# Moving the start addresses of weights and moving rows in SBUF in a mixture-of-experts convolution

**Profile.** The page is one execution under the profiler, slowest core; times in us unless marked ns, Lnnn a source line. Parts: engine busy times, 40 slices in busy tenths (PEclk is TensorE's granted clock), DMA queues, the critical chain, the costliest instruction groups (busy, mean ns, idle before and its releaser), DMA issues.

```text
span 2456.9 us, 27415 instructions
## 1 busy us (share of the span) xinstructions
PE 2443.2 (99%) x11368; PEld 2012.2 (82%) x11368; DVE 1372.8 (56%) x2637; ACT 462.6 (19%) x735; POOL 53.3 (2%) x36
## 2 busy tenths in 40 slices
PE   8999999999999999999999999999999999999999
PEld 6888888888888888888888888888888888888887
DVE  8755546455554656546555464555546465465443
ACT  3211111111211121111111121112111211111111
POOL 0000000000000000000000000000000000000000
PEclk9999999999999999999999999999999999999999
DMA  5222022211222113121220223112221131212210
GB/s 185 90 85 100 28 90 83 102 67 51 75 85 92 67 51 119 41 92 67 86 98 27 91 80 105 67 51 71 89 92 67 51 115 45 92 67 67 78 47 26
DMA packets 127516, 189.55 MB, mean 77 GB/s; under 512 B 16032, under 2 KB 80800, under 8 KB 127392
## 3 DMA queue, kind: packets, MB, share of 16 engines
q1 hardware_dynamic: 127392, 187.80, 22.3%
HBM read 146.03 MB, written 41.75 MB: 76 GB/s over the span
## 4 chain that ended last, share of the span: by engine, by line
PE 98%; DVE 1%; DMA 1%; ACT 0%; issue 0%; POOL 0%; SPq 0%; DVEq 0%; POOLq 0%
PE y_ps L473 16%; PE y_ps L474 16%; PE y_ps L475 16%; PE z_ps L454 16%; PE z_ps L455 16%; PE z_ps L456 16%; PE g_ps L313 1%; PE z_ps L431 0%; DMA rows<-rows_dram 0%; DMA x_raw<-in_x 0%; DMA rows_dram<-wrow 0%; PE z_ps L894 0%; POOL rstd L280 0%; DVE res L530 0%; DVE h_lo L512 0%
## 5 line engine op out<-in xcount | busy, mean ns | idle before, releaser
L501 DVE SCALAR_TENSOR_TENSOR hid<-z_ps,b_sb,rows 128x512 f32<-128x512 f32 x583 | 435.9, 748 | 871.7 <-PE z_ps L456 745.7
L508 ACT ACTIVATE h_hi<-hid 128x512 fp32r<-128x512 f32 x588 | 369.7, 631 | 1737.2 <-DVE hid L501 1731.7
L473 PE MATMUL y_ps<-h_lo,w_hi 128*128 128x512 f32 x1764 | 686.5, 389 | 0.6 <-DVE h_lo L512 0.6
L475 PE MATMUL y_ps<-h_hi,w_hi 128*128 128x512 f32 x1764 | 686.2, 389 | 0.0
L474 PE MATMUL y_ps<-h_hi,w_lo 128*128 128x512 f32 x1764 | 686.2, 389 | 0.0
L454 PE MATMUL z_ps<-x_lo,w_hi 128*128 128x512 f32 x1737 | 677.7, 390 | 0.0
L455 PE MATMUL z_ps<-x_hi,w_lo 128*128 128x512 f32 x1737 | 676.2, 389 | 0.0
L456 PE MATMUL z_ps<-x_hi,w_hi 128*128 128x512 f32 x1737 | 675.8, 389 | 0.0
L512 DVE SCALAR_TENSOR_TENSOR h_lo<-hid,h_hi 128x512 fp32r<-128x512 f32 x588 | 400.9, 682 | 2.9 <-ACT h_hi L508 2.7
L473 PEld LDWEIGHTS y_ps<-h_lo,w_hi 128*128 128x128 f32 x1764 | 331.1, 188 | 70.4 <-DVE h_lo L512 1.0
L475 PEld LDWEIGHTS y_ps<-h_hi,w_hi 128*128 128x128 f32 x1764 | 331.1, 188 | 68.9
(11 more groups left out here) (102 smaller groups left out, 322.8 us busy)
## 6 DMA issues: line engine op xcount, KB each, us to landing
rows<-rows_dram SPq DMA_DIRECT2D x48, 1280.0 KB, 8.1
x_raw<-in_x SPq DMA_DIRECT2D x62, 588.0 KB, 6.0
res<-in_x SPq DMA_DIRECT2D x18, 768.0 KB, 5.6
out<-res SPq DMA_DIRECT2D x17, 768.0 KB, 4.3
rows_dram<-w_in SPq DMA_DIRECT2D x30, 98.0 KB
w_in<-in_w SPq DMA_DIRECT2D x3, 576.0 KB, 10.6
res<-in_x SPq DMA_DIRECT2D x2, 744.0 KB, 6.6
out<-res SPq DMA_DIRECT2D x2, 744.0 KB, 4.0
```

What stands on the lines that cost most here:

```text
L473: nc.tensor.matmul(y, w2_hi[:, e, k, ms], h_lo[:, slot], start=first, stop=False)
L475: ins = nc.tensor.matmul(y, w2_hi[:, e, k, ms], h_hi[:, slot], start=False, stop=last)
L501: nc.vector.scalar_tensor_tensor(hid[:, q % HIDS], z_ps[:, q % ZB], b1_sb[:, e, k:k + 1], coef, ALU.add, ALU.mult).then_inc(scaled, 1)
L508: nc.scalar.activation(h_hi[:, q % RING], hid[:, q % HIDS], ACT.Relu).then_inc(hhi_ready, 1)
```

**Timings so far.**

| what | value |
|---|---|
| time, median of 2 runs | 2458.69 us (2458.55 to 2458.82) |
| span of the profiled execution | 2456.9 us |
| TensorE products busy | 2443.2 us, 99% |
| TensorE weight loads busy (they overlap the products) | 2012.2 us, 82% |
| VectorE busy | 1372.8 us, 56% |
| ScalarE busy | 462.6 us, 19% |
| granted TensorE clock, mean | 1.000 |
| HBM traffic | 76 GB/s over the span |

**Computes.**

```python
def moe(x, gate_w, gate_b, w1, b1, w2, b2):          # x: (32, 384, 28, 28), float32
    scores = softmax(x_flat @ gate_w + gate_b, -1)   # 4 experts
    top_v, top_i = top_k(scores, 2)
    top_w = softmax(top_v, -1)
    present = (top_i[:, :, None] == arange(4)[None, None, :]).any(0)
    coef = einsum('ke,kbhw->ebhw', present, wmap)    # wmap: top_w per rank and pixel
    hdn = relu(einsum('bchw,edc->ebdhw', x, w1) + b1[:, None, :, None, None])
    y = einsum('ebdhw,eod->ebohw', hdn, w2) + b2[:, None, :, None, None]
    return einsum('ebohw,ebhw->bohw', y, coef)

out = x + moe(group_norm(x, groups=32), ...)
```

**Patch.** No instruction is added, removed or reordered. The rows of h and x move into one tensor, h first, and x starts 8 bytes further. Each expert's four weight parts stand in one tensor, with 8 (for the last expert 24) bytes ahead of them, and some small tensors (`st`, `b1_sb`, `b2_sb`, `gw_in`, `stT`, `order`, `gb`) are placed between these. In a partition and modulo 512 bytes, the weights of experts 0 to 3 then start at -32, +256, -64 and -16 bytes from the rows of x, and at -24, +264, -56 and -8 bytes from the rows of h. Before, all these distances were 0. The places of the other tensors shift with it.

```diff
--- before.py
+++ after.py
@@ -28,6 +28,8 @@
 EARLY = 5
 WARM = 7
 SCAN_LINKS = 35
+ROW_SHIFT = 2
+SKEWS = (8, 8, 8, 24)
 
 
 def pieces(t):
@@ -85,19 +87,36 @@
         def sem(name):
             return ctx.enter_context(nc.semaphore(name))
 
-        x_hi = sb("x_hi", [P, 2, NJ, T], f32r)
-        x_lo = sb("x_lo", [P, 2, NJ, T], f32r)
-        h_hi = sb("h_hi", [P, RING, T], f32r)
-        h_lo = sb("h_lo", [P, RING, T], f32r)
-        w1_hi = sb("w1_hi", [P, E, NJ, HID], f32r)
-        w1_lo = sb("w1_lo", [P, E, NJ, HID], f32r)
-        w2_hi = sb("w2_hi", [P, E, NK, C], f32r)
-        w2_lo = sb("w2_lo", [P, E, NK, C], f32r)
-        gw_in = sb("gw_in", [P, NJ, E])
-        gw_pad = sb("gw_pad", [P, NJ, 32])
-        gb = sb("gb", [P, E])
+        h_x = sb("h_x", [P, 2 * RING * T + ROW_SHIFT + 4 * NJ * T], f32r)
+
+        def moving(at, ring):
+            return h_x[:, at:at + ring * T].rearrange("p (r t) -> p r t", t=T)
+
+        h_hi, h_lo = moving(0, RING), moving(RING * T, RING)
+        x_hi, x_lo = [moving(2 * RING * T + ROW_SHIFT + i * 2 * NJ * T, 2 * NJ).rearrange(
+            "p (h j) t -> p h j t", h=2) for i in range(2)]
+        st = sb("st", [P, 2, 32])
         b1_sb = sb("b1_sb", [P, E, NK])
         b2_sb = sb("b2_sb", [P, E, NJ])
+        gw_in = sb("gw_in", [P, NJ, E])
+
+        w1_hi, w1_lo, w2_hi, w2_lo = [], [], [], []
+
+        def expert_weights(e):
+            skew = SKEWS[e] // 4
+            w_of = sb(f"w_of{e}", [P, 4 * NJ * HID + skew], f32r)
+            for i, part in enumerate((w1_hi, w1_lo, w2_hi, w2_lo)):
+                at = i * NJ * HID + skew
+                part.append(w_of[:, at:at + NJ * HID].rearrange("p (j d) -> p j d", j=NJ))
+
+        expert_weights(0)
+        stT = sb("stT", [P, 2, GROUPS_PER_32, 4])
+        expert_weights(1)
+        order = sb("order", [P, GJ, E])
+        gb = sb("gb", [P, E])
+        expert_weights(2)
+        expert_weights(3)
+        gw_pad = sb("gw_pad", [P, NJ, 32])
 
         x_raw = sb("x_raw", [P, SLOTS, NJ, PIX])
         rows = sb("rows", [P, 2, ROWS, T])
@@ -124,8 +143,6 @@
         lg_pix2, wpix2 = [pair_of(i).rearrange("p (c r) -> p c r", r=32) for i in (2, 3)]
 
         st6 = sb("st6", [P, NJ * HALVES, 6])
-        st = sb("st", [P, 2, 32])
-        stT = sb("stT", [P, 2, GROUPS_PER_32, 4])
         pad = sb("pad", [1, 1])
         gsum = sb("gsum", [P, GROUPS_PER_32])
         gmean = sb("gmean", [P, GROUPS_PER_32])
@@ -156,7 +173,6 @@
         w_second = sb("w_second", [P, PJ])
         wpix = sb("wpix", [P, GJ, 32])
         wrow = sb("wrow", [P, GJ * 32])
-        order = sb("order", [P, GJ, E])
         pick = sb("pick", [P, GJ, E])
         pick_max = sb("pick_max", [P, GJ])
         onehot = sb("onehot", [P, 2, GJ, E])
@@ -405,8 +421,8 @@
         def weight_lo(dve, which, e):
             src, hi, lo, ready = ((w1_in, w1_hi, w1_lo, w1lo_ready), (w2_in, w2_hi, w2_lo, w2lo_ready))[which]
             dve.wait_ge(whi_ready[which], e + 1)
-            nc.vector.tensor_tensor(lo[:, e].rearrange("p j d -> p (j d)"), src[e],
-                                    hi[:, e].rearrange("p j d -> p (j d)").bitcast(f32),
+            nc.vector.tensor_tensor(lo[e].rearrange("p j d -> p (j d)"), src[e],
+                                    hi[e].rearrange("p j d -> p (j d)").bitcast(f32),
                                     ALU.subtract).then_inc(ready, 1)
 
         def mm1_early(pe, u, chunks, terms, counts=False):
@@ -426,7 +442,7 @@
                         pe.wait_ge(early_done, q - ZB + 1)
                     ks = slice(k * P, (k + 1) * P)
                     for j in range(NJ):
-                        w = (w1_hi, w1_lo)[term[0] == "l"][:, u, j, ks]
+                        w = (w1_hi, w1_lo)[term[0] == "l"][u][:, j, ks]
                         x = (x_hi, x_lo)[term[1] == "l"][:, 0, j]
                         ins = nc.tensor.matmul(z_ps[:, q % ZB], w, x, start=(i == 0 and j == 0),
                                                stop=(i == 2 and j == NJ - 1))
@@ -451,9 +467,9 @@
                 ks = slice(k * P, (k + 1) * P)
                 for j in range(NJ):
                     hi, lo = x_hi[:, t % 2, j], x_lo[:, t % 2, j]
-                    nc.tensor.matmul(z, w1_hi[:, e, j, ks], lo, start=(j == 0), stop=False)
-                    nc.tensor.matmul(z, w1_lo[:, e, j, ks], hi, start=False, stop=False)
-                    ins = nc.tensor.matmul(z, w1_hi[:, e, j, ks], hi, start=False, stop=(j == NJ - 1))
+                    nc.tensor.matmul(z, w1_hi[e][:, j, ks], lo, start=(j == 0), stop=False)
+                    nc.tensor.matmul(z, w1_lo[e][:, j, ks], hi, start=False, stop=False)
+                    ins = nc.tensor.matmul(z, w1_hi[e][:, j, ks], hi, start=False, stop=(j == NJ - 1))
                 ins.then_inc(z_ready, 1)
 
         def mm2(pe, u):
@@ -470,9 +486,9 @@
                     first, last = e == 0 and k == 0, e == E - 1 and k == NK - 1
                     if first and t:
                         pe.wait_ge(out_ready, t * NJ - NJ + m + 1)
-                    nc.tensor.matmul(y, w2_hi[:, e, k, ms], h_lo[:, slot], start=first, stop=False)
-                    nc.tensor.matmul(y, w2_lo[:, e, k, ms], h_hi[:, slot], start=False, stop=False)
-                    ins = nc.tensor.matmul(y, w2_hi[:, e, k, ms], h_hi[:, slot], start=False, stop=last)
+                    nc.tensor.matmul(y, w2_hi[e][:, k, ms], h_lo[:, slot], start=first, stop=False)
+                    nc.tensor.matmul(y, w2_lo[e][:, k, ms], h_hi[:, slot], start=False, stop=False)
+                    ins = nc.tensor.matmul(y, w2_hi[e][:, k, ms], h_hi[:, slot], start=False, stop=last)
                     if tail and k == NK - 1:
                         ins.then_inc(tail_product, 1)
             if not tail:
@@ -740,7 +756,7 @@
             def weight_hi(which, e):
                 src, hi, loaded = ((w1_in, w1_hi, w1_loaded), (w2_in, w2_hi, w2_loaded))[which]
                 act.wait_ge(loaded[e], 16)
-                nc.scalar.copy(hi[:, e].rearrange("p j d -> p (j d)"), src[e]).then_inc(whi_ready[which], 1)
+                nc.scalar.copy(hi[e].rearrange("p j d -> p (j d)"), src[e]).then_inc(whi_ready[which], 1)
 
             weight_hi(0, 0)
             for j in range(NJ):
@@ -891,7 +907,7 @@
                 if j == 0:
                     pe.wait_ge(whi_ready[0], 1)
                 for k in range(NK):
-                    nc.tensor.matmul(z_ps[:, k], w1_hi[:, 0, j, k * P:(k + 1) * P], x_hi[:, 0, j],
+                    nc.tensor.matmul(z_ps[:, k], w1_hi[0][:, j, k * P:(k + 1) * P], x_hi[:, 0, j],
                                      start=(j == 0), stop=False)
             mm1_early(pe, 0, range(NK), ("lh", "hl"))
             mm1_early(pe, 1, range(NK), ("hh", "hl", "lh"), counts=True)
```

**Estimate beforehand.** TensorE's pace was taken to bound the kernel. From 2458 us, half of the 13.3 ns loss, 6.7 ns on each of 10,584 products, would save 71 us: 2390 us predicted, range 2322 to 2468 us.

**After the run.** Change in run time: +2.5%.

The kernel became slower: 2520.68 us against 2458.69 us, a ratio of 1.0252 (95% interval 1.0235 to 1.0268), 62.0 us more. The span of the profiled execution grew from 2456.9 to 2518.9 us, also 62.0 us.

What follows compares the result with a forecast made beforehand.

Steps and rivals of the forecast that it cites:

- What bounded the kernel: Whole kernel: TensorE's 128x512 products set the end at the full 2.4 GHz clock; all other engines wait for it.
- What the distance between two products is made of: TensorE's product step: 226.7 ns is 213.3 ns for 512 columns plus 13.3 ns lost; half, 71 us, would be saved.
- The forecast's rival: TensorE's products: the 32 lost cycles belong to the change of weights whatever the addresses; 2458 us, chance 0.38 within 2%.
- meetings: Weights and rows read from the same residue meet in memory repeatedly; if all the loss, the change could save 141 us.
- The risk of odd starts: Odd multiples of 8 bytes or a worse distance: 13.3 ns more on a quarter of products, 2494 us; slower chance 0.19.

**Why the prediction was wrong.**

**What bounded the kernel: right.** It was said that only TensorE's pace counts. The span grew by 62.0 us, TensorE's busy time by 61.9 us, it makes 98% of the chain before and after, nearly all by the six groups of 128x512 products, and the granted clock was 1.000 in both. The busy sums of VectorE and ScalarE moved by less than 2 us.

**What the distance between two products is made of: this step failed.** The forecast took 226.7 ns as 213.3 ns for 512 columns, plus 13.3 ns lost because weights and rows started at the same place modulo 512 bytes and so met in the memory. Moving them apart was to win half of it. No placement won anything. With the rows left in place and weights at +16, or with x and weights at -16 bytes from each other, the products with x step at 226.7 ns, the same as at distance 0; -64 bytes gave 228.9 ns, +256 gave 227.8 (and 227 once the run had settled), -32 and +32 gave 233.3. In the changed kernel and six more placements no expert came below 226.7 ns. The equal starts of before are the best found, and moving weights and rows apart won back none of the 13.3 ns. The forecast's rival, that these belong to the change of weights whatever the addresses are, fits the floor of 226.7 ns, but no run tested it, and its time of 2458 us missed as well, since addresses do cost. That the loss was caused by meetings had no row behind it: the trace before had one distance only, 0, and can't say what another would do. The Trainium skill's page "TensorE: Matmul & The Clock Gate", in "Back-to-back issue gap", gives N / 2.4 + 2.5 ns for an isolated product, 518 cycles for 512 columns, and about 131 ns a product for a sustained stream of weight loads and products of that width. Here, with a weight load under each product, the best trace shows 226.7 ns, 544 cycles at 2.4 GHz, and the measurement decides.

**The risk of odd starts: named, and priced too low.** The forecast set 2494 us for starts at odd multiples of 8 bytes or one bad distance, by charging 13.3 ns to a quarter of the products. All of them pay, and each less. With everything 8 bytes further and all distances 0 the kernel took 2504.20 us in one run, 231.1 ns a step (4.4 ns more) in all four experts and both layers.

**The main cause of the 62 us.** The median step of the back-to-back products, 10,584 in all, got 4.1 to 12.6 ns longer, by expert and layer, because the weights and rows that TensorE reads left the common start of before. Both halves of the change do it. With the rows of x and all the weights 8 bytes lower than in the changed kernel, so that only distances of -32, +256, -64 and -16 bytes are left, the kernel took 2485.66 us: 27.0 us are from those distances, and 35.0 us went with the 8 bytes. With everything 8 bytes further and distance 0, 45.4 us came. The two do not add up (27.0 + 45.4 = 72.4), and in the changed kernel not every product has both in full: the rows of h did not move, and their distances to the weights differ by 8 bytes. With x, where both are there, the medians come out above the sum of the two parts for experts 1 to 3 (expert 2: 2.2 ns for the distance, 4.4 ns for the 8 bytes, 12.6 ns together) and below it for expert 0 (6.6 and 4.4 ns, together 6.6). The distances are the cause of their part and not the expert or its place: with -32 bytes handed from expert 0 to expert 1, expert 1 went from 227.8 to 233.3 ns and expert 0, now at -16, from 233.3 to 227.0 ns.

**What stays open.** Why a place costs what it costs. A distance modulo 512 does not decide it: weights at +16 bytes stepped at 226.7 ns with x and at 233.7 ns with h. Nor does the address alone: in one tile of that kernel the same products with x stepped at 233.3 ns, and in the changed kernel expert 2's products with x settle at 240.0 ns, or at 229.6 ns behind the gate products. A run keeps a pace that can depend on what ran ahead of it, so a median belongs to its place in this order of experts too. A shift by a multiple of 16 bytes is not free either: everything 16 bytes further, at distance 0, stepped at 230.0 ns (2493.09 us), while weights alone at +16 or -16 left the products with x at 226.7 or 227.0 ns. That rows and loads meet in the memory would fit an effect of distance that settles into a pattern, but no run took the loads or the moved rows away, so it is argued and not shown. Rows moved alone against weights that stay at the start of before were tried at 8 bytes only, in two of the four experts (233.3 ns).

**What to carry to other kernels.**

Where products of TensorE run back to back, read the distance between their starts in the timeline, by tensor; it shows a tax of a few ns a product that no busy share shows (TensorE was at 99% in all kernels here). Start the float32r weights and moving rows at the same place modulo 512 bytes, and measure the step again after any change of the tensors ahead of them, for the same place is not enough: a shift of everything by 16 bytes cost 1.4%, one by 8 bytes 1.8%. Where parts can stand at different distances, give each part another one and read them all from one trace. Then confirm a reading in a kernel where all parts stand alike, for runs inherit a pace from one another: at +8 bytes everywhere the step was 231.1 ns, and beside experts at -8 it was 233.3 ns in about half the runs. And a trace with one distance says nothing of what another would give.

**What the runs showed of the hardware.**

- The start of TensorE's operands in SBUF has a price, between 0 and 12.6 ns on a 128x512 float32r product of 226.7 ns. The Trainium skill's page "SBUF — State Buffer", in "Operand start alignment", states that an operand must start at a multiple of its element size and that this is about legality, not speed; all the starts here, the one at 4 bytes too, are legal by that rule, and the kernels took up to 2.5% longer.
- Weights alone 4 bytes off: 232.2 ns. Weights alone 8 bytes off: 230.7 ns at +8, 233.3 ns at -8. Weights at +32 or -32: 233.3 ns with x. All at +16: 230.0 ns.
- Products from the same addresses can lock into different paces by what ran before them. Expert 2 with x after the change settles at 240.0 ns, and behind the gate products at 229.6 ns. With all starts of expert 1 at +8 and other experts' weights at 0 it is 231.1 or 233.3 ns. With weights alone at +16 the products with x take 226.7 ns in 47 tiles and 233.3 ns in one.
- Behind the gate products the first distance is long, 0.34 us, before the change and after. At the common start of before, the steps are uneven for some ten products more and then return to 227 ns.
